# Moving the queries' way out of PSUM from VectorE to ScalarE in an adaptive-layernorm attention block

**Profiler page.** How to read it: one execution, slowest core, us unless ns; L and a number is a source line. 1 busy time by engine, 2 the same in 40 slices (tenths; PEclk the granted TensorE clock), 3 DMA queues, 4 the chain that set the end, 5 groups by cost and what they waited for, 6 DMA issues and landing times.

```text
span 222.2 us, 3976 instructions; the slowest of 8 cores (220.4 to 222.2 us)
## 1 busy us (share of the span) xinstructions
PE 214.5 (97%) x1348; PEld 183.3 (82%) x1348; DVE 150.4 (68%) x396; ACT 110.8 (50%) x253; POOL 0.9 (0%) x8
## 2 busy tenths in 40 slices
PE   6989999999999999999999999999999999997985
PEld 6979999999999999997877767676777777784865
DVE  1766856777768779837766865876868876755551
ACT  5024445553644455543965744665666665535420
POOL 1000000000000000000000000000000000000000
PEclk9999999999999999999999999999999999999999
DMA  5999898998996991097136799959644832332001
GB/s 101 294 310 357 233 313 302 254 279 287 227 336 229 293 297 75 3 220 252 47 111 171 185 220 288 316 164 329 204 102 167 305 77 69 94 94 66 31 0 47
DMA packets 17011, 43.07 MB, mean 194 GB/s; under 512 B 2144, under 2 KB 2656, under 8 KB 16352
## 3 DMA queue, kind: packets, MB, share of 16 engines
q1 hardware_dynamic: 16704, 42.74, 64.3%
q10 hardware_dynamic: 288, 0.08, 0.2%
HBM read 42.55 MB, written 0.26 MB: 193 GB/s over the span
## 4 chain that ended last, share of the span: by engine, by line
PE 78%; DMA 10%; DVE 5%; ACT 2%; issue 2%; SPq 2%; DVEq 0%; ACTq 0%
PE bank L782 19%; PE bank L840 15%; PE bank L777 13%; PE bank L896 9%; PE bank L866 5%; DMA w_raw<-wmod_late 5%; PE bank L888 5%; DMA wv_raw<-wmod_early 5%; PE bank L878 3%; PE bank L990 2%; PE bank L808 2%; PE bank L929 1%; DVE work L606 1%; PE bank L903 1%; PE bank L918 1%
## 5 line engine op out<-in xcount | busy, mean ns | idle before, releaser
L840 PE MATMUL bank<-w_hi,hcat 128*128 128x512 f32 x128 | 45.2, 434 | 0.5 <-DVE v L620 0.4
L782 PE MATMUL bank<-hcat,w_hi 128*128 128x256 f32 x240 | 44.8, 287 | 0.0
L782 PEld LDWEIGHTS bank<-hcat,w_hi 128*128 128x128 f32 x240 | 37.2, 191 | 0.0
L782 PE MATMUL bank<-hcat,w_lo 128*128 128x256 f32 x120 | 33.9, 283 | 0.0
L777 PE MATMUL bank<-h,w_raw 128*128 128x128 f32 x256 | 31.2, 275 | 0.0
L896 PE MATMUL bank<-wo_raw,oT 128*128 128x512 f32 x58 | 29.8, 595 | 0.4 <-ACT oT L402 0.4
L777 PEld LDWEIGHTS bank<-h,w_raw 128*128 128x128 f32 x256 | 30.1, 192 | 0.1
L840 PEld LDWEIGHTS bank<-w_hi,hcat 128*128 128x128 f32 x128 | 23.8, 189 | 5.6 <-DVE v L620 0.9
L606 DVE CUSTOM_DVE_ANT_0 work<-bank,rk 128x256 f32<-128x256 f32 x32 | 13.5, 423 | 18.6 <-PE bank L866 17.5
L396 ACT ACTIVATE work<-bank 128x256 f32<-128x256 f32 x32 | 12.3, 383 | 26.1 <-PE bank L878 26.1
L840 PE MATMUL bank<-w_lo,hcat 128*128 128x512 f32 x64 | 25.2, 394 | 0.0
(11 more groups left out here) (136 smaller groups left out, 277.1 us busy)
## 6 DMA issues: line engine op xcount, KB each, us to landing
w_raw<-wq SPq DMA_DIRECT2D x16, 512.0 KB, 6.2
wv_raw<-wv SPq DMA_DIRECT2D x32, 256.0 KB, 7.0
wo_raw<-wo SPq DMA_DIRECT2D x32, 256.0 KB, 3.8
w_raw<-wk SPq DMA_DIRECT2D x14, 512.0 KB, 6.7
w_raw<-wmod_late SPq DMA_DIRECT2D x4, 1024.0 KB, 7.3
wv_raw<-wmod_early SPq DMA_DIRECT2D x4, 512.0 KB, 8.7
w_raw<-wk SPq DMA_DIRECT2D x4, 256.0 KB, 12.8
w_raw<-w_ffn SPq DMA_DIRECT2D x1, 1024.0 KB, 8.2
```

The source lines that it names most:

```text
L782: last = mm(k_place(n), lhs[:, s, n % 2, k, :], hcat[:, k, rhs], start=k == 0 and i == 0, stop=k == KT - 1 and i == 2)
L840: last = mm(v_bank[t][:, :], hcat[:, k, lhs], rhs[:, s], start=k == 0 and i == 0, stop=k == KT - 1 and i == 2)
```

**Starting point.**

- time, median of 3 (range): 223.84 us (223.51 to 224.24)
- profiled execution: its own time, span of the slowest core: 224.01 us, 222.2 us
- spans of the eight cores: 220.4 to 222.2 us, granted TensorE clock 1.0 on all
- TensorE matmul busy: 214.5 us (97%)
- VectorE busy: 150.4 us (68%)
- ScalarE busy: 110.8 us (50%)
- DMA, mean: 194 GB/s

**Computes.**

```python
mod = (silu(c) @ wmod).reshape(4, 6, 1, 512)            # sa, ca, ga, sb, cb, gb; ga and gb kept off zero
h = layernorm(x) * (1 + ca) + sa                        # x: (4, 256, 512)
q, k, v = h @ Wq + bq, h @ Wk + bk, h @ Wv + bv         # inner width 4096 = 32 heads of 128
q = gq * q * rsqrt(mean(q*q, -1) + 1e-6)                # RMS over all 4096 columns of a token
k = gk * k * rsqrt(mean(k*k, -1) + 1e-6)
attn = softmax(q @ k.T / sqrt(128))                     # for each head
x = x + ga * ((attn @ v) @ Wo + bo)
h = layernorm(x) * (1 + cb) + sb
x = x + gb * (h @ W.T + bias + lora(h))
```

**Modification.**

`gain_q` leaves VectorE for ScalarE. There it is one Identity activation per head, with gq·gk as scale and `gained` = gq·gk·bq as bias, right behind the pair's squares; the last pair's stands between the value splits `hi_wv(5)` and `hi_wv(6)`. `gain` and the new `gained` are made by VectorE ahead of the first modulation instead of behind the split of h. The first weighting on TensorE also waits for all queries.

```diff
@@ ScalarE
+            def gain_q(p):
+                act.wait_ge(gain_ready, 2)
+                for n in (2 * p, 2 * p + 1):
+                    nc.scalar.activation(qT[:, n], q_place(n), ACT.Identity, scale=gain[:, n:n + 1],
+                                         bias=gained[:, n:n + 1]).then_inc(q_ready, 1)
...
             hi_head(2)
             square_k(0)
             hi_head(3)
+            gain_q(0)
             for p in range(1, PAIRS):
                 if p > 1:
                     square_k(p - 1)
                 if p + 1 < PAIRS:
                     square_q(p)
+                    gain_q(p)
                 if p <= WHOLE_HI:
                     hi_w(p + 1)
...
             nc.scalar.activation(table[:, 2:3], ones[:, 0:1], ACT.Exp)
             hi_wv(5)
+            gain_q(PAIRS - 1)
             hi_wv(6)
...
-            act.wait_ge(gain_ready, 2)
+            act.wait_ge(gain_ready, 3)
@@ VectorE, ahead of the first modulation
+            dve.wait_ge(small_in, 32)
+            nc.vector.tensor_tensor(gain[:, :], vec[:, VEC_GQ, :], vec[:, VEC_GK, :], ALU.mult).then_inc(gain_ready, 1)
+            dve.wait_ge(gain_ready, 1)
+            nc.vector.tensor_tensor(gained[:, :], gain[:, :], vec[:, VEC_BQ, :], ALU.mult).then_inc(gain_ready, 1)
+            nc.vector.tensor_scalar(lora_col[:, 1:2], lora_col[:, 0:1], LORA_SCALE, None, ALU.mult).then_inc(gain_ready, 1)
...
             for k in range(KT):
                 split_h(k)
-            dve.wait_ge(small_in, 32)
-            nc.vector.tensor_tensor(gain[:, :], vec[:, VEC_GQ, :], vec[:, VEC_GK, :], ALU.mult).then_inc(gain_ready, 1)
-            nc.vector.tensor_scalar(lora_col[:, 1:2], lora_col[:, 0:1], LORA_SCALE, None, ALU.mult).then_inc(gain_ready, 1)
-
...
-            def gain_q(p):
-                dve.wait_ge(q_squared, 2 * p + 2)
-                dve.wait_ge(gain_ready, 1)
-                for n in (2 * p, 2 * p + 1):
-                    nc.vector.tensor_scalar(qT[:, n], q_place(n), vec[:, VEC_BQ, n:n + 1], gain[:, n:n + 1],
-                                            ALU.add, ALU.mult).then_inc(q_ready, 1)
...
-            gain_q(0)
             bias_k(0)
...
-                if p + 1 < PAIRS:
-                    gain_q(p)
...
             bias_k(PAIRS - 1)
             lo_wv(3)
-            gain_q(PAIRS - 1)
             lo_wv(4)
@@ TensorE, weigh(n)
+                if n == 0:
+                    pe.wait_ge(q_ready, H)
```

More of the change, by code:

```diff
@@ L98, in adaln_block @@
         gain = sb("gain", [P, H])
+        gained = sb("gained", [P, H])
         c_sb = sb("c_sb", [P, KT])
```

**After the run.** New time over old: 1.0061, so slower.

The changed kernel takes 225.33 us (median of 19 runs, 224.60 to 226.57); the kernel before, run beside it, 224.23 us (19 runs, 223.18 to 225.96). The recorded ratio of the two is 1.0061, with a 95% interval of 1.0042 to 1.0081, so the change costs about 1.4 us (224.23 x 0.0061); the two medians alone are 1.10 us apart, which lies in the interval too. The forecast was 224.35 us, within 0.3% and not slower.

The account below looks back on a forecast made before the run. TensorE was taken to set the pace through the projections; the only added term was 0.51 us of its wait on the way into softmax: 223.84 + 0.51 = 224.35 us, range 223.85 to 224.9 us.

Parts of the forecast that it names:

- VectorE's 32 query instructions free nothing: Projections: TensorE has no waits there for VectorE or ScalarE, so taking these instructions off VectorE saves no time.
- the way into the softmax is where the last pair costs: Between two value splits on ScalarE: the last pair starts everything behind it 0.51 us later, and TensorE's wait grows by that.
- 0.51 us for a query pair: ScalarE: a new query pair costs the same as a pair of the same shape, 0.51 us to the next instruction's start.
- these stay fed: Projections: the next keys' low half would end near 32.1 us, ahead of the key matmuls that want it near 33.3.
- its way to the slower side: Loop of splits, key biases, squares and queries: at 0.7 us a pair, keys come late, about 225.2 us; slower 0.30.
- The early factors: Moving the gain early makes VectorE's first modulation some 0.5 us later, with nothing added to the total.
- The wait for a DMA that was to take up the delay: VectorE's third modulation waits for a DMA, which takes up the some 0.5 us by which the first is later.

**Why the prediction was wrong: the pair was costed too short, and the loop that it lengthens closes on itself.**

**The main cause.** The change made the kernel about 1.4 us slower (ratio 1.0061, interval 1.0042 to 1.0081; the medians, 224.23 and 225.33 us, are 1.10 us apart) through two waits of TensorE, both from where the query instructions stand on ScalarE: 0.90 us in the projections (from the first query matmul to the first value matmul), where they stand between the squares and the split of the next key weights, and 0.70 us on the way into the softmax (from there to the matmul that waits for VectorE's copy of the values), where the last two stand between two value splits. With the projections' query instructions moved behind that split the projections took 75.18 us, what they took before the change (76.08 with it). With the last two moved behind the second exponential the way into the softmax took 10.88 us again (11.58 with the change). With both moves the kernel was 1.0013 (0.9988 to 1.0039) times as long as before, although all query work stayed on ScalarE.

**That VectorE's 32 query instructions free nothing: right.** VectorE's busy time fell by 10.5 us, and no stretch of TensorE got shorter.

**That the way into the softmax is where the last pair costs: right in place, wrong in size.** The forecast added 0.51 us there, the matmul that waits for VectorE's copy of the values started 0.70 us later. Nothing behind it took this up: the rest of the kernel, from that matmul to the end of the last one, was 116.15 us before and 116.27 after.

**The term that was mis-sized: 0.51 us for a query pair.** The forecast put the two query instructions of a pair at 0.51 us on ScalarE; they take 0.69. The 0.51 was read from the squares, which have the same shape. But those read one column of constants, the bias, and the new instruction reads two, factor and bias. An instruction takes 464 ns against the squares' 362, and a pair 0.69 us from its start to the next instruction's. The kernel before had the right row. In its groups with shapes kept apart, the same function on the same 128x128 from PSUM with two columns stands a few lines below the squares (busy us, mean ns of one):

```profile
L331 ACT ACTIVATE work<-bank,vec 128x128 f32<-128x128 f32 x28 | 8.7, 362 | 3.4 <-PE bank L777 3.3
...
L434 ACT ACTIVATE wv_raw<-bank,mod 128x128 f32<-128x128 f32 x2 | 0.8, 454 | 0.3 <-PE bank L984 0.3
```

The test: with the factor column left out, everything else in place, an instruction took 370 ns, a pair 0.51 us, and the way into the softmax 11.40 us, 0.52 us more than before the change and thus the forecast's term. The Trainium skill's page "ScalarE: Activation LUTs" (section "What ACT_TABLE_LOAD costs") states that each per-partition pointer operand of an activation (here a column of factors or biases) adds about 93 ns; the trace agrees, with 464 - 370 = 94 ns.

**The step that failed: "these stay fed".** The forecast held that the key matmuls would not wait for the low halves of their weights. It moved one low half back by one query pair, to an end near 32.1 us against a need near 33.3 us, and stopped there. On core 0 of the changed kernel that low half ended near 33.35 us, and the key matmuls waited for it. Two things were wrong with the forecast's step. First, two query pairs stand ahead of the first whole split, and the lateness is handed on: the next key bias waits in VectorE's order behind the low half, the next squares wait for that bias, and the next split for those squares. In the changed kernel the first whole low half starts 10.46 us after the first query matmul, against 9.07 us before the change (core 0 and the core profiled before, on neither of which its weight came late); the 1.39 us between them are two pairs of 0.69 us. Second, the round of that loop is 4.75 us with a pair of 0.69 us, more than the 4.66 us that TensorE needs for a pair, so that the delay can't be worked off in the four rounds for which the loop lasts; behind them ScalarE splits one pair further ahead. With the factor column left out and thus a pair of 0.51 us the round was 4.57 us. The 4.66 us are in the chain of core 0 before the change, from one pair's queries to the next (start, us, what):

```profile
30.76 1.79 PE bank L777 x16
32.55 2.87 PE bank L782 x24
35.42 1.79 PE bank L777 x16
```

The forecast had this loop as its way to the slower side, with a round of about 4.6 us and 225.2 us if a pair takes 0.7 us, and gave slower 0.30. That is what happened, and the row of 454 ns pointed to it. That 225.2 lies so near the measured 225.33 us is in part luck: about 0.4 us of the loss came from a gap that this way did not contain, and the kernel before itself came out at 224.23 us instead of the 223.84 that the forecast started from.

**What neither the forecast nor its way to the other side had: 0.46 us on VectorE.** In the changed kernel VectorE waits that long, with its semaphore (the signal that its input is ready) there, before the low half of the third pair whose weights are split, and the loop's first round is 5.16 us. With sixteen small instructions added ahead of it, in time in which VectorE had idled, the gap was gone, the first round was 4.75 us, and the projections took 75.70 us instead of 76.08. With the factor column left out the gap was there, the first round was 4.98 us and the others 4.57, and the projections took 75.24 to 75.36 us on four cores, against 75.18 before the change, and 75.49 to 75.93 us on the four on which a key weight landed late. What makes the gap is open.

**The early factors: as forecast, no cost that shows.** In the kernel with both moves they are still made early, and the first query matmul starts at 16.05 us against 15.99 before (medians of the cores, which range over more than 1 us). The wait for a DMA that was to take up the delay is there on seven of the eight cores before and with both moves, and on five of the changed kernel, so it does so on most cores and not on all.

**What to carry to other kernels.**

Cost a moved instruction from a row with the same function, shape, memory and number of operand columns: the groups with shapes kept apart often have one from another stage, and 0.09 us each was enough here to tip a loop. When work moves to an idle engine, write down the closed loop through that engine and compare its round with the bottleneck's, and not only the one deadline: an engine busy half the time can stand in a loop with 2% of slack. Put moved work behind the instruction that others wait for, where the engine would have idled, and not ahead of it.

**What the runs showed of the hardware.**

A second column operand made a 128x128 activation from PSUM 94 ns longer (370 to 464 ns).

VectorE started one instruction 0.46 us after its semaphore instead of the usual 0.045 us, at the same place of its program (the 60th recorded instruction) in the changed kernel and in the four kernels that left VectorE's program as it was, after 2.6 to 3.4 us of idling. With sixteen small instructions added ahead of it the same instruction started 0.045 us after its semaphore, after 2.9 us of idling, and no other instruction of VectorE showed such a gap, the new 60th included. What makes it stays open.
